# An attention-product and feed-forward kernel: the quantisation of ctx in two passes of 512 columns, four token tiles inside them, four tiles turned by transposing DMAs

## The edit

Ctx is quantised in two passes: first the left 512 columns of all eight row blocks, then the right 512. In each pass TensorE multiplies every piece into four token tiles, a tile's half in one PSUM bank, and VectorE adds tiles 0 to 3 in two halves (`addtop`, `addend`). Tiles 4 to 7 are multiplied as before. Their normalised values go straight into ps_t, ScalarE makes the high part from xo, VectorE the low part, and a transposing DMA (`flip`, 128 rows of 2,048 f16) turns both into nT; tiles 0 to 3 are turned by TensorE as before. The offset banks of ps_t alternate by piece. Two one-column operations of VectorE become tensor_scalar. The last maximum of ctx is taken in pieces of 1024, 512 and 512 columns. Factor block 7 is summed by VectorE, not GpSimd. The orders of all engines are new.

```diff
@@ orders and constants
+C_LAST = [(0, D), (D, D + H), (D + H, 2 * D)]
+C_TOPS = C_UNITS - 1 + len(C_LAST)
...
-    dev.31 sroot.0 scale.x0 scale.x4 offset.x0 offsettop.x4 scale.x1 scale.x2 offset.x1 offset.x2 above.x1
-    scale.x3 offset.x3 scale.x5 floor.x1 above.x2 offsetend.x4 floor.x2 above.x3 offset.x5 floor.x3 scale.x6
-    above.x5 floor.x5 offset.x6 scale.x7 above.x6 floor.x6 offset.x7 offsetend.c0 scaleend.c0 offsettop.c0
-    scaletop.c0 scale.c1 offsetend.c1 offsettop.c1 scale.c2 offsettop.c2 offsetend.c2 scale.c3 offsettop.c3
-    offsetend.c3 scale.c4 offsettop.c4 offsetend.c4 scale.c5 offsettop.c5 offsetend.c5 scale.c6 offsettop.c6
-    offsetend.c6 scale.c7 offsettop.c7 offsetend.c7 above.x7 bound.00 floor.x7 square.0 norm.0 square.1 high.0
-    norm.1 square.2 bound.01 high.1 norm.2 square.3 high.2 square.4 norm.3 fhigh.00 fhigh.01 high.3 norm.4
-    square.5 norm.5 high.4 square.6 norm.6 high.5 square.7 bound.10 high.6 norm.7 high.7 bound.11 fhigh.10
...
+    dev.31 sroot.0 scale.x0 scale.x4 scale.x1 offset.x0 scale.x2 offsettop.x4 scale.x3 offset.x1 offset.x2
+    above.x1 above.x2 floor.x1 floor.x2 offsetend.x4 scale.x5 offset.x3 above.x3 floor.x3 offset.x5 scale.x6
+    scale.x7 offset.x6 above.x5 above.x6 floor.x5 floor.x6 offset.x7 offsettop.c0 scaletop.c0 scaletop.c1
+    offsettop.c1 scaletop.c2 offsettop.c2 scaletop.c3 offsettop.c3 scaletop.c4 offsettop.c4 scaletop.c5
+    offsettop.c5 scaletop.c6 offsettop.c6 scaletop.c7 scaleend.c0 offsettop.c7 scaleend.c1 offsetend.c0
+    scaleend.c2 offsetend.c1 scaleend.c3 scaleend.c4 offsetend.c2 above.x7 offsetend.c3 scaleend.c5 scaleend.c6
+    offsetend.c4 offsetend.c5 floor.x7 offsetend.c6 scaleend.c7 offsetend.c7 square.0 square.1 norm.0 bound.00
+    high.0 norm.1 square.2 high.1 bound.01 norm.2 square.3 high.2 square.4 norm.3 fhigh.00 fhigh.01 square.5
+    high.3 high.4 square.6 norm.4 high.5 norm.5 high.6 square.7 norm.6 bound.10 high.7 norm.7 bound.11 fhigh.10
...
-    ctx.10 lesstop.x4 ctx.11 roundend.x4 ctx.12 ctx.13 lessend.x4 ctx.14 ctx.15 ctx.16 ctop.0 cscale.0 alpha.0
-    roundend.c0 lessend.c0 roundtop.c0 lesstop.c0 roundend.c1 roundtop.c1 lesstop.c1 lessend.c1 roundtop.c2
-    roundend.c2 lesstop.c2 lessend.c2 roundtop.c3 roundend.c3 lesstop.c3 lessend.c3 roundtop.c4 roundend.c4
-    lesstop.c4 lessend.c4 roundtop.c5 roundend.c5 lesstop.c5 lessend.c5 roundtop.c6 roundend.c6 lesstop.c6
-    lessend.c6 roundtop.c7 roundend.c7 lesstop.c7 lessend.c7 add.0 add.1 inverse.0 add.2 inverse.1 low.0
-    inverse.2 add.3 ftop.0 low.1 add.4 inverse.3 low.2 inverse.4 fscale.0 add.5 flow.00 flow.01 add.6 low.3
-    inverse.5 add.7 low.4 result.00 inverse.6 ranks.13 result.01 low.5 ranks.14 inverse.7 result.02 low.6
-    result.03 ranks.15 twos.12 result.04 low.7 ftop.1 fscale.1 result.05 flow.10 result.07 flow.11 result.06
-    result.15 result.13 result.11 result.10 result.16 result.14 result.17 result.12
...
+    roundend.x4 lesstop.x4 ctx.11 ctx.12 ctx.13 lessend.x4 ctx.14 ctx.15 ctx.16 ctx.17 ctop.0 cscale.0 alpha.0
+    roundtop.c0 lesstop.c0 roundtop.c1 lesstop.c1 roundtop.c2 lesstop.c2 roundtop.c3 lesstop.c3 roundtop.c4
+    lesstop.c4 roundtop.c5 lesstop.c5 roundtop.c6 lesstop.c6 roundtop.c7 lesstop.c7 roundend.c0 addtop.0
+    roundend.c1 lessend.c0 lessend.c1 addtop.1 addtop.2 roundend.c2 roundend.c3 lessend.c2 addtop.3 lessend.c3
+    roundend.c4 lessend.c4 roundend.c5 lessend.c5 roundend.c6 lessend.c6 roundend.c7 lessend.c7 addend.0
+    addend.1 inverse.0 addend.2 inverse.1 ranks.7 low.0 addend.3 inverse.2 low.1 add.4 inverse.3 low.2 ftop.0
+    inverse.4 fscale.0 add.5 flow.00 flow.01 add.6 inverse.5 low.3 ranks.13 low.4 inverse.6 add.7 result.00
+    low.5 twos.12 result.01 inverse.7 low.6 result.02 ranks.14 low.7 result.03 ranks.15 result.04 ftop.1
+    fscale.1 result.05 flow.10 flow.11 result.07 result.06 result.15 result.13 result.11 result.10 result.16
...
-    fours.4 twos.4 fours.5 ones.4 twos.5 fours.6 ones.5 twos.6 fours.7 ones.6 twos.7 fours.8 ones.7 twos.8
-    bias.0 fours.9 twos.9 round.x7 fours.10 less.x7 twos.10 ones.10 ones.9 way.1 bias.1 mask.7 bias.2 bias.3
-    fours.11 twos.11 ones.11 ones.8 bias.4 bias.5 bias.6 fours.12 bias.7 ones.12 way.2 way.3
...
+    round.x6 less.x6 fours.4 twos.4 fours.5 ones.4 twos.5 fours.6 twos.6 ones.5 round.x7 ones.6 fours.8 bias.0
+    fours.9 fours.10 twos.8 twos.9 twos.10 ones.10 bias.1 ones.9 fours.11 way.1 less.x7 fours.12 twos.11 bias.2
+    bias.3 ones.11 ones.8 ones.12 bias.4 bias.5 bias.6 bias.7 way.3 way.2
...
-    chunkend.0 chunktop.0 suma.1 chunktop.1 chunkend.1 sumb.1 chunktop.2 chunkend.2 suma.2 chunktop.3 chunkend.3
-    sumb.2 chunktop.4 chunkend.4 suma.3 chunktop.5 chunkend.5 sumb.3 chunktop.6 chunkend.6 chunktop.7 chunkend.7
-    product.2 turn.0 product.3 turn.1 product.4 turn.2 product.5 fmax.0 product.6 turn.3 product.7 turn.4
-    second.00 second.01 turn.5 second.02 turn.6 second.03 second.04 turn.7 second.05 fmax.1 second.07 second.06
-    second.15 second.13 second.11 second.10 second.16 second.14 second.17 second.12
...
+    chunktop.0 chunktop.1 chunktop.2 suma.1 chunktop.3 chunktop.4 chunktop.5 chunktop.6 chunktop.7 sumb.1 suma.2
+    sumb.2 chunkend.0 chunkend.1 chunkend.2 chunkend.3 chunkend.4 chunkend.5 chunkend.6 chunkend.7 suma.3 sumb.3
+    turn.0 turn.1 product.4 turn.2 product.5 fmax.0 product.6 turn.3 second.00 product.7 second.01 second.02
+    second.03 second.04 second.05 fmax.1 second.07 second.06 second.15 second.13 second.11 second.10 second.16
+    second.14 second.17 second.12
...
+TOP_AFTER_TURN[1] = TB
+SYNC_ORDER = """
+    load.0 load.1 load.2 load.3 load.4 load.5 load.6 load.7 load.8 load.9 load.10 load.11 load.12 load.13
+    load.14 flip.4 load.15 flip.5 flip.6 flip.7 store.0 store.1 store.2 store.3 store.4 store.5 store.6 store.7
+    store.8 store.9 store.10 store.11 store.12 store.13 store.14 store.15
+"""
+TURNED = 4
...
+HALF_SEQ = [(('x', 4), h) for h in range(2)] + [(('c', k), h) for h in range(2) for k in range(KT)]
+WIDE = 4
...
+        def halves(t):
+
+            words = (dscr[:, 1, :], dscr[:, 0, :], nbuf[:, 0, :], nbuf[:, 1, :])[t - TURNED]
+            return words.bitcast(F16).rearrange("p (s n) -> p s n", s=2)
...
-        def product(t):
-
-            return ps_att[t % 2], (att_done, t + 1)
+        def bank(t):
+
+            return ps_att[t // 2][:, (t % 2) * H:(t % 2 + 1) * H]
+
+        def offset_bank(m, h):
+
+            j = HALF_SEQ.index((QSEQ[m], h)) % 2
+            return ps_t[:, j * H:(j + 1) * H]
...
-                        sp.dma_start(ring_slot(i)[:, 0:D], src[:, 0:D]).then_inc(st_in[ring_of(i)], 16)
-                        sp.dma_start(ring_slot(i)[:, D:2 * D], src[:, D:2 * D]).then_inc(c_last, 16)
+                        for (a, b), landed in zip(C_LAST, [st_in[ring_of(i)]] + c_last):
+                            sp.dma_start(ring_slot(i)[:, a:b], src[:, a:b]).then_inc(landed, 16)
...
+            def flip(t):
+
+                sp.wait_ge(lo_done, t + 1)
+                sp.dma_start_transpose(nT[:, t, :, :].rearrange("p s (k n) -> p (s k) n", k=KT),
+                                       halves(t).rearrange("p s n -> p (s n)")).then_inc(n_turned[t], 16)
+
+            run_order(SYNC_ORDER, {'load': load, 'flip': flip, 'store': store})
...
-                    i = Q_HALVES.index(QSEQ[m])
-                    if i:
-                        act.wait_ge(half_done[h], i)
+                    y, _, _ = quantised(m)
+                    d = offset_bank(m, h)
+                    j = HALF_SEQ.index((QSEQ[m], h))
+                    if j >= 2:
+                        q, before = HALF_SEQ[j - 2]
+                        act.wait_ge(*q_half(QSEQ.index(q), before))
                     if QSEQ[m] in Q_DIRECT:
                         act.wait_ge(sw_ready, 1)
-                        act.activation(half(d, h), half(c_tile(QSEQ[m][1])[0], h), ACT.Abs, scale=col(SWU)) \
+                        act.activation(d, half(c_tile(QSEQ[m][1])[0], h), ACT.Abs, scale=col(SWU)) \
                             .then_inc(half_offset[h], 1)
+                        return
+                    if QSEQ[m][0] == 'c':
+                        act.wait_ge(half_scaled[h], QSEQ[m][1] + 1)
                     else:
                         act.wait_ge(y_scaled, Q_ACT.index(QSEQ[m]) + 1)
-                        act.activation(half(d, h), half(y, h), ACT.Abs, scale=ULP_AT).then_inc(half_offset[h], 1)
+                    act.activation(d, half(y, h), ACT.Abs, scale=ULP_AT).then_inc(half_offset[h], 1)
...
             def norm(t):
                 act.wait_ge(scale_done, t + 1)
-                act.activation(nbuf[:, t % 2, :], xo[:, t, :], ACT.Identity, bias=ln_col(t, L_NMR),
+                if t >= TURNED:
+
+                    act.wait_ge(lo_done, t)
+                    act.wait_ge(fmax_read, 1)
+                elif t >= 2:
+                    act.wait_ge(nt_done, t - 1)
```

(129 more changed lines are left out.)

29 lines of the change are left out of this document (11 added, 18 removed).

## The computation

```python
def _fp8_quant_dequant(x):
    amax = jnp.max(jnp.abs(x))
    scale = FP8_E4M3_MAX / jnp.maximum(amax, EPS)
    q = jnp.clip(x * scale, -FP8_E4M3_MAX, FP8_E4M3_MAX).astype(jnp.float8_e4m3fn)
    return q.astype(jnp.float32) / scale
...
x_dq = _fp8_quant_dequant(_layernorm(x))        # x, ctx: (4, 1024, 1024)
w_dq = _fp8_quant_dequant(ctx_2048)
x = x + jnp.einsum('bmk,bkn->bmn', x_dq, w_dq) + mask
x = x + jnp.einsum('btd,rde->bte', _layernorm(x), factors) / math.sqrt(8) + bias   # factors: (8, 1024, 1024)
```

## Where the time went without the edit

| | |
|---|---|
| time, median of 3 | 215.04 us (213.56 to 215.62) |
| the profiled execution | 212.68 us, its span on the slowest core 210.8 us |
| busy, share of the span | PE 56%, DVE 76%, ACT 71%, POOL 62% |
| matmuls of the first product (L901, 512 columns) | 128, 31.7 us |
| matmuls of the second product (L969, 256 columns) | 384, 77.8 us by modelled ends |
| transposes on TensorE (L862) | 128, 23.9 us |
| stores y<-xo, 128 KB each | 16, median 1.7 us from issue to landing |
| DMA over the span | 249 GB/s; 330 to 370 GB/s in most slices before us 158 |

### Profiler output for the unedited kernel

How to read it: one execution, slowest core, us unless ns; L and a number is a source line. 1 busy time by engine, 2 the same in 40 slices (tenths; PEclk the granted TensorE clock), 3 DMA queues, 4 the chain that set the end, 5 groups by cost and what they waited for, 6 DMA issues and landing times.

```text
span 210.8 us, 2289 instructions; the slowest of 8 cores (207.0 to 210.8 us)
## 1 busy us (share of the span) xinstructions
PE 118.2 (56%) x714; PEld 85.9 (41%) x714; DVE 159.9 (76%) x221; ACT 150.6 (71%) x238; POOL 129.7 (62%) x90
## 2 busy tenths in 40 slices
PE   5400035534330000000039999699999999999994
PEld 2000025322220000000027777155556989888883
DVE  0257578999999999999889999846998799651111
ACT  2499999999999808997977888779957783600000
POOL 1233476999975101939999689999989996100000
PEclk9999999999999999999999999889999999999999
DMA  4999999999999999999999999599980001111111
GB/s 124 266 322 325 348 351 334 345 339 331 336 367 320 367 345 348 351 334 296 274 376 322 358 331 317 157 291 303 334 351 3 28 25 53 48 52 53 50 50 54
DMA packets 9377, 52.59 MB, mean 249 GB/s; under 512 B 1042, under 2 KB 3090, under 8 KB 3348
## 3 DMA queue, kind: packets, MB, share of 16 engines
q1 hardware_dynamic: 9364, 52.44, 74.3%
HBM read 50.34 MB, written 2.10 MB: 249 GB/s over the span
## 4 chain that ended last, share of the span: by engine, by line
DVE 27%; PE 22%; DMA 21%; ACT 12%; issue 12%; POOL 4%; ACTq 1%; SPq 1%; DVEq 0%; POOLq 0%
PE ps_f L969 10%; PE ps_att L901 10%; DMA ctxo<-c_own 9%; DVE cmx L676 8%; DMA wq<-c_rest 7%; DMA xo<-x_own 5%; DVE ctxo L732 4%; ACT ps_att L541 4%; ACT f_hi L530 3%; DVE wq L741 2%; DVE sqm L681 2%; ACT ps_t L594 2%; DVE dscr L798 2%; POOL dscr L453 2%; PE ps_t L862 2%
## 5 line engine op out<-in xcount | busy, mean ns | idle before, releaser
L862 PE MATMUL ps_t<-ident,nbuf 128*128 128x128 f32 x128 | 23.9, 349 | 37.1 <-POOL nbuf L443 22.6
L969 PE MATMUL ps_f<-f_hi,xnT 128*128 128x256 f16 x256 | 42.9, 273 | 0.2 <-DVE f_lo L836 0.2
L862 PEld LDWEIGHTS ps_t<-ident,nbuf 128*128 128x128 f32 x128 | 19.8, 182 | 42.8 <-POOL nbuf L443 31.5
L969 PE MATMUL ps_f<-f_lo,xnT 128*128 128x256 f16 x128 | 34.9, 273 | 0.0
L901 PE MATMUL ps_att<-wq,xqT 128*128 128x512 bf16 x128 | 31.7, 394 | 1.8 <-DVE xo L773 1.3
L681 DVE TENSOR_REDUCE sqm<-ps_att 128x1 f32<-128x1024 f32 x22 | 26.6, 1215 | 6.3 <-ACT ps_att L541 6.2
L887 PE MATMUL ps_t<-ident,sc 128*128 128x128 f32 x4 | 1.5, 372 | 48.0 <-DVE sc L709 31.4
L969 PEld LDWEIGHTS ps_f<-f_hi,xnT 128*128 128x128 f16 x256 | 25.0, 98 | 3.3 <-issue 0.4
L844 DVE SCALAR_TENSOR_TENSOR xo<-ps_f,sc,xo 128x256 f32<-128x256 f32 x16 | 7.7, 481 | 17.5 <-PE ps_f L969 17.4
L887 PEld LDWEIGHTS ps_t<-ident,sc 128*128 128x128 f32 x4 | 0.6, 158 | 49.0 <-issue 48.4
L901 PEld LDWEIGHTS ps_att<-wq,xqT 128*128 128x128 bf16 x128 | 12.7, 101 | 17.3 <-issue 4.0
(11 more groups left out here) (131 smaller groups left out, 341.7 us busy)
## 6 DMA issues: line engine op xcount, KB each, us to landing
stage<-x_rest SPq DMA_DIRECT2D x8, 1024.0 KB, 17.9
stage<-c_rest SPq DMA_DIRECT2D x8, 1024.0 KB, 13.0
stage<-fac SPq DMA_DIRECT2D x8, 1024.0 KB, 19.7
ctxo<-fac SPq DMA_DIRECT2D x6, 1024.0 KB, 9.0
xo<-x_own SPq DMA_DIRECT2D x4, 1024.0 KB, 11.7
ctxo<-c_own SPq DMA_DIRECT2D x4, 1024.0 KB, 21.5
wq<-x_rest SPq DMA_DIRECT2D x4, 1024.0 KB, 22.5
wq<-c_rest SPq DMA_DIRECT2D x3, 1024.0 KB, 12.9
```

The lines of the kernel that those rows point to most:

```text
L862: last = pe.transpose(dst[:, k * P:(k + 1) * P], src[:, k * P:(k + 1) * P], ident[:, :])
L969: last = pe.matmul(dst, nT[:, t, s, k * P:(k + 1) * P], ff[:, cb, k, :], start=(k == 0 and i == 0), stop=(k == KT - 1 and i == len(parts) ...
```

## Measured

Run time went up by 2.7%.

The kernel with the change took 222.96 us (median of 6, 219.2 to 228.9), the kernel before 214.57 us on the same chip. Four of the six runs, the profiled one among them, had some cores at a lower clock, cores 6 and 7 above all; the comparison leaves these runs out, and the profiles are read on core 0. The ratio is 1.0268 (95% interval 1.0207 to 1.0330): 2.7% slower. The span of core 0 went from 208.5 to 214.9 us.

The account below looks back on a forecast made before the run. Loads bind until about us 107, then one chain through ctx's scale, sixteen pieces and TensorE, with VectorE limiting the low factors (near 183). Last 21.13 us and stores unchanged, the span ends 3.5 to 4 us earlier: 211.2 us, range 206.5 to 216.5.

Parts of the forecast that it names:

- Four products instead of six and four turns instead of eight, 10.4 us less behind the pieces: TensorE behind the ctx pieces: products 3.45 us each, turns 0.87 us each; 10.4 us less, 3 us given back for a sum.
- The forecast of 182 by TensorE alone: Start of the second column half, counting TensorE only: near 182 instead of 186.9, after the factor sum and normalisation waits.
- The last piece near 133.5, 1 us lost in all: Ctx pieces: 2.7 us saved ahead, eaten by four VectorE additions of about 0.7 us and short waits; 132.5 becomes near 133.5.
- The one-column operation takes 2.29 us and will take 0.16: VectorE's L723 ahead of the pieces: 2.29 us where neighbours take 0.16, and as tensor_scalar it should take that too.
- Waits of about 3 us while the first two tiles are normalised: TensorE behind the pieces: waits of about 3 us during the first two normalisations, set against the 10.4 us less.
- VectorE limits this; the last low factors near 183: Before the second column half: VectorE, busy 9.79 of 10 us, gains a 2.3 us factor block; last low factors near 183.
- The transposes take 3 to 5 us each; the last is just in time: Four transposing DMAs of 512 KB for tiles 4 to 7: 3 to 5 us each, the last landing just in time.
- The strongest way to the other side: Transposes on one queue take 8 us or more each, TensorE waits for tile 7: about 218 us; slower overall 0.15.

## Review

### Why the prediction was wrong

Forecast were 211.2 us, 3.8 us faster; measured was a kernel 2.7% slower, by about 5.7 us, outside the range of 206.5 to 216.5. The main cause: TensorE was already full while ctx was quantised (no wait from 109.1 to 131.8 us on core 0 of the kernel before, busy 14.95 of 15 us) and nearly full behind it (9.95 of 10 us between 145 and 155). So the products of two tiles, moved from behind the pieces to between them, saved it nothing, and they were missing behind the pieces as filler. At the point where TensorE has done the same work, the start of tile 4's product, it is 7.0 us later than before (149.2 against 142.2 on core 0). 2.1 us of this lie in a first factor load that landed later. In a kernel that only issued the last factor load ahead of the transposing DMAs it was 5.4 us later, 1.0 us of it by that load. The rest of the change gave back 3.5 us of turns and lost 2.8 us in waits, mostly for the transposing DMAs.

- **Four products instead of six and four turns instead of eight, 10.4 us less behind the pieces**, with 3 us given back for a factor sum and 1 us more for the pieces. This step failed. The count was right, but it looked only at one side of the boundary. Between the pieces TensorE got 6.9 us of products and gave up a sum of 3.5 us, in a stage that it already filled; I granted the stage 1 us more. From its first factor sum to the end of these products it took 22.6 us before and 27.3 after. When the first factor sum was put between the two passes, the last piece did come at 133.7, where I had put it, and VectorE then waited 6.9 us for TensorE; that kernel, with the last load first as well, took 3.7% more than before. Of the 10.4 us only the four turns (3.5 us) could be saved. The forecast of 182 by TensorE alone also left out my own 1 us for the pieces: 186.9 - 10.4 + 3 + 3 + 1 is 183.5.
- **The last piece near 133.5, 1 us lost in all.** This term was mis-sized: on core 0 the last piece came at 137.6 where before had 131.1, 6.5 us later. 1.4 us of this is ctx's maximum, known at 108.7 instead of 107.3. From that maximum to the last piece before took 23.8 us and after 28.9. The four additions cost about 2.8 us, as counted; not counted were 1.9 us in which VectorE waited for TensorE at the first of them, and a pace of 1.32 instead of 1.28 us for each of the sixteen pieces.
- **The one-column operation takes 2.29 us and will take 0.16.** A row of one core was taken for all. It took 2.2 to 2.3 us on two of the eight cores and 0.16 to 0.51 on the other six, where VectorE went on to wait about 1 us for ScalarE. As tensor_scalar it takes 0.21 us, and the wait for ScalarE stands behind it (1.06 us on core 0), so that some 1 us was to be saved on two cores and nothing on six. Its length follows GpSimd: on every core it ended with the operation that GpSimd was in, or in the 0.1 us between two of them. Two cores of the kernel before, the slowest core (7) first and then core 0, with GpSimd's operation at that time (start us, us):

```profile
109.98 2.28 DVE L723 SCALAR_TENSOR_TENSOR sc<-sc 128x1 f32<-128x1 f32 x1
```

```profile
109.89 2.35 POOL L477 TENSOR_TENSOR xqT<-dscr,xnT 128x1024 bf16<-128x1024 f32 x1
```

```profile
109.00 0.25 DVE L723 SCALAR_TENSOR_TENSOR sc<-sc 128x1 f32<-128x1 f32 x1
```

```profile
106.88 2.35 POOL L472 TENSOR_TENSOR xnT<-xnT,dscr 128x1024 f32<-128x1024 f32 x1
```

- **Waits of about 3 us while the first two tiles are normalised.** Near in size (1.20 + 2.65 us), but read as a detail. The moved products used to stand there. The granted clock also fell, to 0.59 between 146 and 149 us, and the turn behind the waits took 2.2 us to the next start, where it takes 0.9.
- **VectorE limits this; the last low factors near 183.** The time was 188.6. From the last piece to the last low factors I had counted 49.5 us; it was 51.0 (before: 53.3 on this core). And they were not what TensorE waited for in the end: it started the last 192 matmuls at 190.9, and in the kernel with the last load ahead of the transposing DMAs it came to them without a wait, at 189.0, with the low factors ready at 188.5.
- **The transposes take 3 to 5 us each; the last is just in time.** The transfer was sized well (4.5 to 5.0 us from issue to landing, 8.2 for one), what it does to the queue was left out: each holds SyncE for 2.0 to 2.4 us, and the one behind a 1 MB load held it for 6.1. TensorE waited 3.2 us for them in all. With that load issued first, no wait for them was left and the kernel was 1.8% slower than before instead of 2.7%.
- **The strongest way to the other side** was named as transposes of 8 us or more in a row and a time of 218 us. That the kernel became slower was foreseen there, but not why: the waits for the transposes are about a third of the loss (0.9 of 2.7%), and TensorE's full stage was not among the ways considered.

In the forecast's own terms, on core 0: the last piece is 6.5 us later, not 1; the stretch from it to the last low factors is 2.3 us shorter, not about 5; and the last 192 matmuls start 2.3 us behind the low factors, not at once. That is the way from 4 us earlier to 6.3 us later.

What was taken out alone does not add up. With the transposes taken out and the two passes kept the kernel took 3.9% more than before, with the two passes taken out and the transposes kept 3.0% more, and with both, the last load first, 1.8% more. So the two passes lose without any transpose, and neither part lost less alone than the two did together.

The Trainium skill, "Advanced Engine Details and Errata", section "X-Bar Transpose (TRN2)", says that transposing DMAs are as fast as regular ones and expects 350 to 400 GB/s. By that 512 KB would move in about 1.4 us, an estimate; here one took 4.2 us at the least from issue to landing, and a plain store of a quarter of the size 1.9 us (median), so the page's rate was not seen at this size. The Trainium skill, "DMA: Bandwidth & Descriptors", section "SDMA does more than copy", names a 256-byte tile for them; core 0's packets rose from 9,377 to 17,840 for 2.1 MB more, 248 bytes each, which is near that.

Left open: what the two passes cost at best. All three kernels that had them without the transposes used lists made for another stage (the first two of them lost 11% by an order that made turns, VectorE and products wait for one another), and no search over orders was tried. The factor block that VectorE now sums (about 2.3 us) was not put back alone.

### What to carry to other kernels

Before work is moved across a boundary on the same engine, look at the engine's busy time on both sides: if it is full on both, the move saves nothing, and what it may take away is the filler of a latency behind the boundary. Compare two kernels at the point where the engine has done the same work, not at the end of a stage. And when a step is taken off TensorE, count the latency of its replacement (issue, transfer, what stands ahead in the queue) against the time at which the next product now wants it, since that time moves forward too.

### What the runs showed of the hardware

- A transposing DMA of 512 KB inside SBUF landed 4.2 to 5.0 us after issue and kept SyncE for 1.5 to 2.4 us; behind a 1 MB load issued just ahead it kept SyncE for 6.1 us, and that one landed after 8.2 us. The order of two lines on that queue was worth about 0.9%.
- Short waits can cost twice. In the kernel before with the transposes alone added and the last load ahead of them, behind idle times of 1.1 and 3.3 us, the granted clock was 0.57 between 181 and 189 us, and 240 matmuls took 28.50 instead of 26.39 us. In a kernel whose order left TensorE idle 3 of 10 us, 24 matmuls that take 2.6 us took up to 5.3. Waits of 1.34 and 0.24 us in the kernel before left the granted clock at 1.00. The Trainium skill, "TensorE: Matmul & The Clock Gate", section "Wait — 56ns, not 53.3ns?", gives 215.7 ns from start to start for 512 columns at 2.4 GHz; the products of 16 such matmuls in 3.45 us (216 ns each) agree.
- The same tiny instruction differed by a factor of fourteen between cores of one run (0.16 to 2.28 us). As scalar_tensor_tensor on 128x1 it ended, on each of the eight cores, when GpSimd's running operation of 2.35 us ended or between two of them; as tensor_scalar it took 0.21 us in the middle of one (110.44 to 110.65 in GpSimd's 109.21 to 111.56 on core 0).
